# Heads of a graph-attention stack: exponentials from row scores, turned by a transposing DMA instead of a second score product

## What was changed

The second score product (`head_exp` on TensorE) and the shift on ScalarE are gone. ScalarE takes the exponentials from the row scores, with the negated row maximum as its bias, half a tile at a time; GpSimd subtracts as before; then one DMA on the SyncE queue transposes the high and the low half of a head, eight blocks of 128x128 in float16, into `p16_t`, which the output product reads. The next head's score product waits for the exponentials instead of for the output, and the output product goes into the slot's other PSUM bank. All lists of steps are replaced. The diff, cut to its core:

```diff
+        p16 = per_seat("p16", [2, C, 2, N], F16)
+        p16_t = per_seat("p16_t", [2, C, 2, C, P], F16)
+        p32 = [[prob[s], xt[s]] for s in range(SLOTS)]
...
-            return bank[s][0][:, 0:C * 3 * (HD + 1)].rearrange("p (c n) -> p c n", c=C)
+            return bank[s][1][:, 0:C * 3 * (HD + 1)].rearrange("p (c n) -> p c n", c=C)
...
+            def flip(s, i, r):
+                u = use(s, i)
+                sp.wait_ge(head_lo[s], u * HEADS + r + 1)
+                sp.sem_inc(flip_asked, 1)
+                sp.dma_start_transpose(p16_t[s][:, r % 2].rearrange("p c l k q -> p (c l k) q"),
+                                       p16[s][:, r % 2].rearrange("p c l n -> p (c l n)")).then_inc(flipped[s][r % 2], 16)
...
# TensorE
-                if r == 1 or r == 2:
-                    pe.wait_ge(head_maxed[s], u * HEADS + r)
-                if r >= 3:
-                    pe.wait_ge(head_read[s], u * HEADS + r - 2)
+                if r >= 1:
+                    pe.wait_ge(head_exp[s], u * HEADS + r)
...
-            def head_exp_t(s, i, r):
-                for k in range(C):
-                    kk = slice(k * P, (k + 1) * P)
-                    pe.matmul(dst[:, k, :], stack[s][:, q % 2, 1, r % 2, kk], stack[s][:, q % 2, 0, r % 2, :],
-                              start=(k == 0), stop=False)
-                for k in range(C):
-                    kk = slice(k * P, (k + 1) * P)
-                    for c in range(C):
-                        mm = pe.matmul(dst[:, k, c * P:(c + 1) * P], shifted[s][:, r % 2, c, kk], identb[:, :],
-                                       start=False, stop=(k == C - 1 and c == C - 1))
...
             def head_output(s, i, r):
-                pe.wait_ge(head_lo[s], u * HEADS + r + 1)
+                pe.wait_ge(flipped[s][r % 2], u * 64 + 16 * (r // 2) + 16)
...
-                        pe.matmul(dst[:, c, :], ht_hi[s][:, r % 2, k, q], right, start=(k == 0), stop=False)
-                        mm = pe.matmul(dst[:, c, HD + 1:], ht_lo[s][:, r % 2, k, q], right[:, HD + 1:],
+                        pe.matmul(dst[:, c, :], p16_t[s][:, r % 2, c, 0, k, :], right, start=(k == 0), stop=False)
+                        mm = pe.matmul(dst[:, c, HD + 1:], p16_t[s][:, r % 2, c, 1, k, :], right[:, HD + 1:],
                                        start=False, stop=(k == C - 1))
...
# ScalarE
-                for c in range(C):
-                    a = act.activation(shifted[s][:, r % 2, c, :], mask[s][:, c, :], ACT.Identity,
-                                       bias=head_max[s][:, r, c:c + 1])
...
-                act.activation(ht_hi[s][:, r % 2], two(s, 1), ACT.Exp)
-                act.activation(ht[s][r % 2][:, :, :], two(s, 1), ACT.Exp).then_inc(head_exp[s], 1)
+                    act.wait_ge(flipped[s][r % 2], u * 64 + 16 * (r // 2))
+                for c in range(C):
+                    act.activation(p16[s][:, r % 2, c, 0, :], two(s, 0)[:, c, :], ACT.Exp, bias=head_max[s][:, r, c:c + 1])
+                for c in range(C):
+                    a = act.activation(p32[s][r % 2][:, c, :], two(s, 0)[:, c, :], ACT.Exp, bias=head_max[s][:, r, c:c + 1])
+                a.then_inc(head_exp[s], 1)
...
# GpSimd
-                pool.tensor_tensor(ht_lo[s][:, r % 2], ht[s][r % 2][:, :, :], ht_hi[s][:, r % 2],
+                pool.tensor_tensor(p16[s][:, r % 2, :, 1, :], p32[s][r % 2][:, :, :], p16[s][:, r % 2, :, 0, :],
                                    ALU.subtract).then_inc(head_lo[s], 1)
...
# SyncE's list of one half turn
-y0 load 0, y0 stack 0, y0 stack 1, y1 load 0, y1 stack 0, y1 stack 1, y0 stack 2, y1 stack 2, y0 stack 3
-y1 stack 3, o0 store 0, o1 store 0
+y0 stack 0, y1 stack 0, y0 stack 1, y1 stack 1, y0 stack 2, y0 flip 0, y1 load 0, y1 flip 0, y1 stack 2
+y1 flip 1, y0 flip 1, y1 stack 3, y1 flip 2, y0 flip 2, y1 flip 3, y0 flip 3, y0 stack 3, y1 flip 4, y0 flip 4
+y1 flip 5, y0 flip 5, y0 load 0, y1 flip 6, y0 flip 6, y1 flip 7, y0 flip 7, o0 store 0, o1 store 0
```

More of the change, by code:

```diff
@@ L54 @@
     "PE": steps_of("""
[L55 to L69, removed]
+y0 turn 0, o0 head_output 7, o1 probs 1, y1 turn 0, o1 attend 1, o0 probs 1, o0 attend 1, y0 project 0
@@ new lines @@
+y0 values 0, y1 project 0, y0 score 0, y1 values 0, o1 turn 2, y1 score 0, o0 turn 2, y0 probs 0, o1 project 2
+o0 project 2, y0 attend 0, y1 probs 0, o0 score 2, o0 values 2, y1 attend 0, o1 score 2, y0 turn 1, o0 probs 2
+o1 values 2, o0 attend 2, y1 turn 1, y0 project 1, o1 probs 2, y1 project 1, y0 values 1, o0 turn 3, o1 attend 2
+y0 head_score 0, y1 values 1, o0 project 3, y1 head_score 0, y0 head_score 1, o0 values 3, o1 turn 3, o0 score 3
+y1 head_score 1, o1 project 3, o1 values 3, y0 head_score 2, o0 probs 3, y1 head_score 2, o1 score 3
@@ new lines @@
+y1 head_output 0, o0 attend 3, y1 head_score 3, y0 head_output 0, y0 head_score 3, o1 probs 3, y1 head_output 1
+y1 head_score 4, o0 turn 4, y0 head_output 1, y1 head_output 2, y0 head_score 4, o1 attend 3, y0 head_output 2
+y1 head_score 5, y1 head_output 3, o0 project 4, y0 head_score 5, o0 values 4, y0 head_output 3, y1 head_score 6
+o1 turn 4, y0 head_score 6, o0 score 4, y1 head_output 4, y0 head_output 4, y1 head_score 7, o1 project 4
+y1 head_output 5, o1 values 4, y0 head_score 7, o0 probs 4, o1 score 4, y0 head_output 5, y1 head_output 6
@@ L70 @@
+o0 attend 4, o1 probs 4, y1 head_output 7, y0 head_output 6, o1 attend 4
 """),
     "DVE": steps_of("""
[L72 to L85, removed]
@@ L86 @@
-o1 values 3, o0 inverse 4, o1 project 4, y1 head_score 5, o0 probs 4, o1 score 4, y0 head_output 4, o1 split 4
-o0 attend 4, o1 inverse 4, o0 stats 4, y1 head_output 3, o1 probs 4, y0 head_score 7, y1 head_score 6, o0 mean 4
-o1 attend 4, o1 stats 4, y1 head_output 4, o1 values 4, o1 mean 4, y0 head_output 5, o0 norm 4, o1 norm 4
+y0 turn 0, o1 attend 1, y0 mask 0, y0 values 0, o1 stats 1, o0 probs 1, y1 turn 0, o1 mean 1, o0 attend 1
+y0 project 0, y1 mask 0, o1 norm 1, o0 stats 1, y1 project 0, y0 split 0, o0 mean 1, y0 score 0, o1 values 3
@@ new lines @@
+o0 norm 1, o1 turn 2, y0 inverse 0, o0 turn 2, y1 score 0, y0 probs 0, o0 values 3, y1 inverse 0, o0 values 4
+o1 project 2, y1 split 0, o0 project 2, y0 attend 0, y0 stats 0, y1 values 0, y0 mean 0, y1 probs 0, o0 score 2
+y0 norm 0, o0 split 2, y1 attend 0, y1 stats 0, o0 inverse 2, y1 mean 0, o0 probs 2, y0 turn 1, y1 norm 0
+o1 score 2, o0 attend 2, o1 split 2, o0 stats 2, y1 turn 1, o0 mean 2, y0 project 1, o1 probs 2, o0 norm 2
+y1 project 1, o1 inverse 2, o0 turn 3, y0 values 1, o0 project 3, y0 head_score 0, o1 attend 2, o1 stats 2
@@ new lines @@
+o1 mean 2, y1 head_score 0, y1 values 1, o1 norm 2, y0 head_score 1, o1 turn 3, o0 score 3, y1 values 2
+o0 split 3, y1 head_score 1, o0 inverse 3, o1 project 3, y0 head_score 2, y1 head_score 2, o0 probs 3
+o1 split 3, o1 score 3, y1 head_output 0, o0 attend 3, y1 head_score 3, o0 stats 3, o0 mean 3, y0 head_output 0
+y0 head_score 3, o0 norm 3, y1 head_output 1, o1 probs 3, y1 head_score 4, y0 head_output 1, o1 inverse 3
+o0 turn 4, y0 head_score 4, y1 head_output 2, o1 attend 3, y1 head_score 5, o1 stats 3, o1 mean 3
@@ new lines @@
+y0 head_output 2, y0 values 2, y0 head_score 5, o1 norm 3, y1 head_output 3, o0 project 4, y1 head_score 6
+y0 head_output 3, y0 head_score 6, o1 turn 4, y1 head_output 4, o0 score 4, o0 split 4, y0 head_output 4
+y1 head_score 7, o1 project 4, o0 inverse 4, y0 head_score 7, y1 head_output 5, o0 probs 4, o1 score 4
+o1 split 4, y0 head_output 5, y1 head_output 6, o0 attend 4, o0 stats 4, o1 inverse 4, o1 probs 4
+y1 head_output 7, y0 head_output 6, o0 mean 4, y1 probs 1, o1 attend 4, y0 head_output 7, o1 stats 4
@@ L89 @@
+o1 values 4, o1 mean 4, o0 norm 4, o1 norm 4
 """),
     "ACT": steps_of("""
[L91 to L99, removed]
@@ L100 @@
-y0 head_exp 6, y0 shift 7, y1 shift 6, y1 head_exp 5
+o1 probs 1, y0 turn 0, y1 turn 0, o0 probs 1, y0 project 0, y1 project 0, y0 values 0, o1 turn 2, y0 score 0
+o0 turn 2, y1 values 0, y0 probs 0, y1 score 0, o0 project 2, o1 project 2, y1 probs 0, o0 values 2, o0 score 2
+o0 probs 2, y0 turn 1, o1 values 2, o1 score 2, y1 turn 1, y0 project 1, o1 probs 2, y1 project 1, y0 values 1
+o0 turn 3, y0 head_exp 0, y1 values 1, o0 project 3, y1 head_exp 0, o0 values 3, o1 turn 3, y0 head_exp 1
+o0 score 3, y1 head_exp 1, o1 project 3, o0 probs 3, o1 values 3, y1 head_exp 2, y0 head_exp 2, o1 score 3
@@ L101 @@
+y1 head_exp 3, o1 probs 3, y0 head_exp 3, o0 turn 4, y1 head_exp 4, y0 head_exp 4, y1 head_exp 5, o0 project 4
+y0 head_exp 5, o0 values 4, o1 turn 4, y1 head_exp 6, y0 head_exp 6, o0 score 4, o1 project 4, y1 head_exp 7
+o0 probs 4, o1 values 4, y0 head_exp 7, o1 score 4, o1 probs 4
 """),
     "POOL": steps_of("""
-y0 residual 0, y1 values 0, o0 values 4, y0 values 0, o1 mean 1, y0 mean 0, y1 residual 0, o0 residual 2
-y1 mean 0, o1 residual 2, o0 mean 2, y0 values 1, y1 residual 1, o1 mean 2, y0 head_exp 0, y1 values 1
@@ L105 @@
[L105 to L109, removed]
```

(92 more changed lines are left out.)

## What the kernel has to compute

```python
q = (x @ Wq + bq).reshape(b, n, 8, 32)          # k and v likewise
scores = einsum('bnhd,bmhd->bhnm', q, k) / sqrt(32)
scores = where(adj == 0, -inf, scores)
attn = softmax(scores, axis=-1)
h = einsum('bhnm,bmhd->bnhd', attn, v).reshape(b, n, 256)
y = h @ Wo + bo + x                              # then a layer norm
```

## Where the time went without the edit

| | before |
|---|---|
| median of three runs | 1613.55 us |
| the profiled execution: time, span | 1614.51 us, 1612.7 us |
| TensorE matmul busy | 93% of the span |
| VectorE busy | 81% |
| ScalarE busy | 62% |
| GpSimd busy | 60% |
| share of 16 DMA engines' span, main queue | 24.1% |
| TensorE's granted clock, mean | 0.972 |

### Profiler output for the unedited kernel

The page is one execution under the profiler, slowest core; times in us unless marked ns, Lnnn a source line. Parts: engine busy times, 40 slices in busy tenths (PEclk is TensorE's granted clock), DMA queues, the critical chain, the costliest instruction groups (busy, mean ns, idle before and its releaser), DMA issues.

```text
span 1612.7 us, 36999 instructions
## 1 busy us (share of the span) xinstructions
PE 1493.7 (93%) x12857; PEld 1400.7 (87%) x13024; DVE 1298.9 (81%) x3283; ACT 998.2 (62%) x2369; POOL 963.4 (60%) x935
## 2 busy tenths in 40 slices
PE   6689999899998999899998999989998999999875
PEld 5579989898998989899898989989898998989865
DVE  4558888788988888798887889878887888888855
ACT  0285857567584766748575684847667585765832
POOL 0174757567575666657665665756665586666643
PEclk7899999999999999999999999999999999999987
DMA  5142214031320413123040312204031230403100
GB/s 159 34 112 68 65 35 111 15 93 41 85 61 28 110 30 86 42 77 69 30 116 9 99 41 77 69 28 106 21 99 42 57 89 28 105 21 73 41 14 13
DMA packets 69540, 100.79 MB, mean 62 GB/s; under 512 B 10336, under 2 KB 40672, under 8 KB 69344
## 3 DMA queue, kind: packets, MB, share of 16 engines
q1 hardware_dynamic: 69344, 98.23, 24.1%
HBM read 22.69 MB, written 8.39 MB: 19 GB/s over the span
## 4 chain that ended last, share of the span: by engine, by line
PE 72%; DVE 16%; issue 6%; POOL 2%; ACT 2%; SPq 1%; DMA 1%; DVEq 0%; POOLq 0%; ACTq 0%
PE bank L397 16%; PE bank L398 14%; PE bank L399 14%; PE bank L433 4%; PE bank L470 4%; PE bank L512 3%; PE bank L484 3%; PE bank L526 2%; DVE stats L835 2%; PE bank L531 2%; PE bank L549 2%; DVE bank L827 2%; PE bank L510 2%; DVE y L852 2%; DVE head_out L865 1%
## 5 line engine op out<-in xcount | busy, mean ns | idle before, releaser
L958 POOL TENSOR_TENSOR rstd<-var_eps,half 128x2 f32<-128x2 f32 x160 | 111.8, 698 | 361.5 <-DVE var_eps L846 358.6
L617 ACT ACTIVATE shifted<-mask,head_max 128x256 bf16<-128x256 bf16 x512 | 231.2, 514 | 43.5 <-DVE head_max L859 43.5
L952 POOL TENSOR_TENSOR ht_lo<-prob,ht_hi 128x512 f16<-128x512 f32 x128 | 149.5, 1174 | 129.4 <-ACT prob L628 129.4
L917 POOL TENSOR_TENSOR xres<-xres,row_b 128x512 f32<-128x512 f32 x160 | 205.8, 1286 | 12.5
L915 POOL TENSOR_TENSOR xres<-y,row_g 128x512 f32<-128x512 f32 x160 | 205.4, 1284 | 4.9 <-POOL xres L909 3.5
L859 DVE TENSOR_REDUCE head_max<-bank 128x2 f32<-128x512 f32 x256 | 172.0, 682 | 32.8 <-PE bank L512 32.5
L627 ACT ACTIVATE ht_hi<-bank 128x512 f16<-128x512 f32 x256 | 153.1, 598 | 67.1 <-PE bank L531 66.2
L602 ACT ACTIVATE prob<-bank,neg_max 128x256 f32<-128x256 f32 x256 | 118.7, 471 | 105.4 <-DVE neg_max L789 105.4
L852 DVE TENSOR_SCALAR y<-bank,mean_var,rstd 128x256 f32<-128x256 f32 x320 | 155.8, 537 | 22.8 <-POOL rstd L958 22.5
L563 ACT ACTIVATE xt_hi<-bank 128x512 fp32r<-128x512 f32 x160 | 94.0, 598 | 124.2 <-PE bank L433 112.9
L397 PE MATMUL bank<-v,xt_hi 128*128 128x256 f32 x512 | 154.3, 301 | 13.1 <-DVE xt_lo L803 13.1
(11 more groups left out here) (162 smaller groups left out, 5309.0 us busy)
## 6 DMA issues: line engine op xcount, KB each, us to landing
stack<-parts SPq DMA_DIRECT2D x512, 128.0 KB, 2.3
xin<-in_x SPq DMA_DIRECT2D x32, 256.0 KB, 2.8
adj_sb<-in_adj SPq DMA_DIRECT2D x32, 256.0 KB, 2.9
out<-xres SPq DMA_DIRECT2D x32, 256.0 KB, 2.2
xt<-in_weights SPq DMA_DIRECT2D x15, 256.0 KB, 2.8
row_g<-in_rows SPq DMA_DIRECT2D x5, 128.0 KB, 3.1
row_b<-in_rows SPq DMA_DIRECT2D x5, 128.0 KB, 3.1
o<-in_weights SPq DMA_DIRECT2D x1, 256.0 KB, 4.4
```

Of the source, the lines that this page charges most:

```text
L617: a = act.activation(shifted[s][:, r % 2, c, :], mask[s][:, c, :], ACT.Identity, bias=head_max[s][:, r, c:c + 1])
L917: pool.tensor_tensor(xres[s][:, :, :], xres[s][:, :, :], wide(f"b{l - 1}"), ALU.add).then_inc(res_made[s], 1)
L952: pool.tensor_tensor(ht_lo[s][:, r % 2], ht[s][r % 2][:, :, :], ht_hi[s][:, r % 2], ALU.subtract).then_inc(head_lo[s], 1)
```

## Expected

The prediction took TensorE to bound the kernel, busy 1493.7 of 1612.7 us. 1613.5 us less 120 us of removed matmuls gave 1493 us, plus 20 us more idle time 1513 us, range 1478 to 1580 us.

## Measured

The edit cost 1.5% of the run time.

The changed kernel took 1636.41 us, median of four runs (1629.74 to 1644.46), against 1613.02 us before, a median of four runs too: a ratio of 1.0146, 95% interval 1.0098 to 1.0195. It is slower, by 23 us. The profiled execution took 1644.46 us with a span of 1642.7 us.

The account below looks back on a forecast made before the run.

Parts of the forecast that it names:

- TensorE loses 120 us of work: Head stage on TensorE: dropping the second score product's matmuls saves 0.47 us per head and graph, 256 times: 120 us.
- The idle time grows by 20 us, from a fuller VectorE and a longer chain per head: TensorE's 119 us idle grows by 20 us: VectorE 87% busy, and ScalarE, GpSimd and a transfer precede each output product.
- A transposing transfer takes 3 to 5 us and is hidden if the lists leave that distance: Between exponential and output product: 256 KB transposing transfer estimated at 3 to 5 us, hidden if the orders leave that distance.
- Spread over 1500 us, one may take 5.9 us before the queue is the limit: Transfer queue: 256 transposing transfers spread over 1500 us, so each may take 5.9 us before the queue itself limits.
- The way to a slower kernel: Transposing transfers run one after another at 7 us each: 256 take 1792 us, kernel 1880 us; slower by over 0.2%: 0.14.

## Looking back

### Why the prediction was wrong

The forecast was 1513 us, 100 us faster than before; the kernel took 1636.4 us and became 23 us slower.

The main cause: every transfer of the kernel is issued in one queue, SyncE's, in a fixed order, and the 256 transposing transfers, at 1.26 us of issue each, wait there behind each other and behind the issues, 0.60 us each, of the 512 stack transfers, which bring the heads' queries and keys to where the score products read them. They come late, TensorE stands still at the output products, and its granted clock falls. With the transfers left out and their buffers kept the kernel took 1531.8 us, so they cost 104.6 us. The number that shows the queue: with the stacks already shrunk to an eighth of their bytes, leaving out three quarters of the stack issues, while all transposing transfers stayed, brought 1627.5 down to 1548.6 us, and the mean delay from a transfer's data to its issue from 2.04 to 0.55 us. In the other direction, a plain copy in place of the transposing transfer took 1567.9 us, and the same copy issued as two halves 1602.7 us.

Point by point:

- **TensorE loses 120 us of work.** Right. With the transfers left out and their buffers kept, its busy time fell by 125.8 us, from 1493.7 to 1367.9 us. In the changed kernel it fell by 80.0 us only, since the same matmuls take longer at a mean granted clock of 0.943 than at 0.976.
- **The idle time grows by 20 us, from a fuller VectorE and a longer chain per head.** Too small: in the changed kernel it grew by 110.0 us. With a transfer that takes no time it grew by 36.6 us and the kernel took 1531.8 us, where 1513 were forecast. This part is the cost of the new lists and the chain, and it is the minor error. The reason given was wrong in part: VectorE did not become fuller. It was busy 81% of that shorter span, as before, and not 87%, since its own busy time fell by 58 us, from 1298.9 to 1241.0 us.
- **A transposing transfer takes 3 to 5 us and is hidden if the lists leave that distance.** Right as a time to landing: 3.4 us in the median, 3.0 to 5.6 us. It was not hidden: TensorE's output products waited 90.3 us for these transfers.
- **Spread over 1500 us, one may take 5.9 us before the queue is the limit.** This is the step that failed, twice. The transfers are not spread: the 16 of a half turn, with the stacks among and before them, are issued in a stretch of 53 us of its 95. And the queue was priced by landing times, with nothing for issue and nothing for the other work in it. In that stretch 41.0 us of issue, 19.2 of them stacks, stand in fixed order; a transfer that is ready finds the queue taken, as the first one did for 4.9 us. Over all transfers the delay was 2.05 us in the mean. An average over the kernel cannot show a queue that is nearly full for half of the time.
- **The way to a slower kernel.** Named, but with the wrong mechanism: 7 us for each transfer, one after another. It took no such time; 1.26 us of issue in a queue already in use was enough. Transfers that arrive late were named too, but only as a reason for the upper end of the range, 1580 us.
- **Full DMA engines**, the tempting reading of the changed kernel's profile, whose DMA share is 0.91 to 1.01 in the head stage, are not the main cause: with the stacks at an eighth of their bytes the share there was 0.59 to 0.90, and the time fell by 9 us.

Where the time went in the profiled executions: from the start to the first store of a result, and from one half turn's first store to the next (mean of ten):

| | first store | one half turn |
|---|---|---|
| before | 215.7 us | 94.6 us |
| after | 237.6 us | 95.2 us |
| a plain copy instead | 224.8 us | 90.8 us |
| a quarter of the stack issues | 220.2 us | 89.6 us |
| no transfer, its buffers kept | 209.9 us | 88.7 us |

In the steady half turns the saving of TensorE, 120/16 = 7.5 us, is just given back: 0.6 us more than before. The slowdown itself, 21.9 of the 30 us of span, lies before the first store. The first head stage lies there: from its first score product to its last output product it took 39.9 us before, 46.8 us after, and 32.0 us with the transfers left out, and TensorE's granted clock from 80 to 120 us was 0.91, 0.67 and 0.87. That this stage has no old graphs' products to hide behind fits the lists, but was not tested by itself.

The Trainium skill, page "Advanced Engine Details and Errata", section "X-Bar Transpose (TRN2)", states that transposing DMAs are as fast as regular ones. The runs here do not agree for 256 KB within SBUF: the transposing transfer took 3.4 us to landing and 1.26 us of issue, the plain copy in its place 2.4 and 0.52 us.

The page "DMA: Bandwidth & Descriptors" of the Trainium skill, section "Rules for kernel authors", says that spreading transfers over several issuing engines brings no bandwidth and saves only issue time. Issue time is what is short here. No run here moved issues to another engine's queue, and none changed the order of SyncE's list, in which twenty stacks stand ahead of a half turn's first transposing transfer; what either would give is open.

### What to carry to other kernels

Price a new transfer three times: its landing, its time on the DMA engines, and its issue in the queue that sends it. Add up the issues of that queue over the stretch in which they must happen, not over the span, and look at what stands ahead of each in the list. Where both the DMA engines and a queue look full, cut the bytes and the number of issues separately; here seven eighths of the stacks' bytes were worth 9 us, and three quarters of their issues, taken away after that, 79 us.

### What the runs showed of the hardware

- A transposing transfer of 256 KB within SBUF held SyncE's queue for 1.26 us (at least 1.23), a plain copy of the same bytes for 0.52 us (at least 0.46), and a copy of half the bytes for at least 0.46 us too: the plain copy's issue did not get shorter with the bytes.
- The 256 transposing transfers raised the packets of the main queue from 69344 to 339680 and its share of the 16 DMA engines from 24.1% to 48.9%; the copies gave 106208 packets and 36.3%. By the differences of share times span, a transposing transfer took about 1.6 us on all engines, a copy about 0.7 us (estimates: (803 - 389)/256 and (568 - 389)/256).
- Taking a stage out of a chain can make a kernel slower, if its buffers go with it: without the transfer and with two buffers the kernel took 1672.8 us, with four 1531.8 us, against 1636.4 us with the transfer.
